# Two PSUM banks of a searched attention network: the output projection and the input and final transposes change places

### Which function is being tuned?

```python
    def _L1_ffn_ref(inputs, ew, act_w, We, be, Wq, Wk, Wv, Wo, ln_g, ln_b):
        ...
        nodes = {-1: inputs}
        lind = 0
        for c in range(NUM_NOD):
            nsrc = min(c + 1, MAX_PREV)
            snode = c - nsrc
            eq, ek, ev = (lind + nsrc - 1, lind, lind + nsrc // 2)
            in_q, in_k, in_v = (c - 1, snode, snode + nsrc // 2)
            q = ew[c, 0] * (nodes[in_q] @ We[eq] + be[eq])
            k = ew[c, 1] * (nodes[in_k] @ We[ek] + be[ek])
            v = ew[c, 2] * (nodes[in_v] @ We[ev] + be[ev])
            o = _mha(q, k, v, Wq[c], Wk[c], Wv[c], Wo[c])
            nodes[c] = act_w[c] * o + q
            lind += nsrc
        out = nodes[NUM_NOD - 1]
        return _layernorm(out, ln_g, ln_b)
    ...
    x = x + jnp.tanh(g_ffn[1]) * _L1_ffn_ref(_layernorm(x, axis=-1), L1_ffn_ew, L1_ffn_act_w, L1_ffn_We, L1_ffn_be, L1_ffn_Wq, L1_ffn_Wk, L1_ffn_Wv, L1_ffn_Wo, L1_ffn_ln_g, L1_ffn_ln_b)
```

### Which lines change?

The output projection and its copy move from bank EVEN to bank ODD. The input transposes and final transposes, with their copies, move from ODD to EVEN. The waits follow: the output projection waits for the v copy of the current slot instead of the qh copy; the transposes wait for the qh copy (or, in the last slots, for the attention copy) instead of the v copy; attend no longer waits for the output's copy, but for the copies of the input or final transposed in the same slot; and the kh projection no longer waits for those.

```diff
@@ def copy_input / copy_final / copy_node (ScalarE)
-                    bank = SCORE + g if g < STREAMS else ODD
+                    bank = SCORE + g if g < STREAMS else EVEN
...
-                    act.activation(fin[:, g % 2, :, :], k.ps[0:S, ODD, :].rearrange("p (b d) -> p b d", b=PAIR), ACT.Copy).then_inc(s["final_copied"], 1)
+                    act.activation(fin[:, g % 2, :, :], k.ps[0:S, EVEN, :].rearrange("p (b d) -> p b d", b=PAIR), ACT.Copy).then_inc(s["final_copied"], 1)
...
-                    with_bias(output_slot(c, st, r * STREAMS + st), EVEN, w.bo, c).then_inc(s["node_done"], 1)
+                    with_bias(output_slot(c, st, r * STREAMS + st), ODD, w.bo, c).then_inc(s["node_done"], 1)
@@ def transpose_input / transpose_final (TensorE)
-                        bank, source = ODD, xn[:, :, :]
+                        bank, source = EVEN, xn[:, :, :]
...
-                            mm = pe.transpose(k.ps[0:S, ODD, b * D + a * P:b * D + (a + 1) * P], last[:, g % 2, a, b * S:(b + 1) * S], k.ident[:, :])
+                            mm = pe.transpose(k.ps[0:S, EVEN, b * D + a * P:b * D + (a + 1) * P], last[:, g % 2, a, b * S:(b + 1) * S], k.ident[:, :])
...
-                def odd_free(t):
-
-                    pe.wait_ge(s["v_copied"], min(t + 1, ITEMS))
+                def even_free(t):
+
+                    if t < ITEMS:
+                        pe.wait_ge(s["qh_copied"], t + 1)
+                    else:
+                        pe.wait_ge(s["att_copied"], min(t - 2, ITEMS))
@@ def project (TensorE)
-                    if m - 1 in input_at:
-                        pe.wait_ge(s["input_copied"], input_at[m - 1] + 1)
-                    if m - 1 in final_at:
-                        pe.wait_ge(s["final_copied"], final_at[m - 1] + 1)
@@ def project_out (TensorE)
-                    pe.wait_ge(s["qh_copied"], min(m + 4, ITEMS))
+                    pe.wait_ge(s["v_copied"], min(m + 4, ITEMS))
...
-                            pe.matmul(k.ps[:, EVEN, a * PS:(a + 1) * PS], w.wq[:, c, i, cut], node_q[:, i, :], start=i == 0, stop=False)
+                            pe.matmul(k.ps[:, ODD, a * PS:(a + 1) * PS], w.wq[:, c, i, cut], node_q[:, i, :], start=i == 0, stop=False)
...
-                            mm = pe.matmul(k.ps[:, EVEN, a * PS:(a + 1) * PS], w.wo[:, c, i, cut], att_t[:, i, :], start=False, stop=i == DC - 1)
+                            mm = pe.matmul(k.ps[:, ODD, a * PS:(a + 1) * PS], w.wo[:, c, i, cut], att_t[:, i, :], start=False, stop=i == DC - 1)
@@ def attend (TensorE)
-                        pe.wait_ge(s["node_done"], m)
+                    if m + 2 in input_at:
+                        pe.wait_ge(s["input_copied"], input_at[m + 2] + 1)
+                    if m + 2 in final_at:
+                        pe.wait_ge(s["final_copied"], final_at[m + 2] + 1)
@@ the slots
                     if t in input_at:
-                        odd_free(t)
+                        even_free(t)
                         transpose_input(input_at[t])
                     if t in final_at:
-                        odd_free(t)
+                        even_free(t)
```

### What does the profiler show before the change?

How to read it: one execution, slowest core, us unless ns; L and a number is a source line. 1 busy time by engine, 2 the same in 40 slices (tenths; PEclk the granted TensorE clock), 3 DMA queues, 4 the chain that set the end, 5 groups by cost and what they waited for, 6 DMA issues and landing times. The chain is left out here.

```text
span 3081.7 us, 61001 instructions
## 1 busy us (share of the span) xinstructions
PE 2949.5 (96%) x23332; PEld 2265.5 (74%) x23332; DVE 2023.7 (66%) x4378; ACT 1456.3 (47%) x2845; POOL 649.1 (21%) x952
## 2 busy tenths in 40 slices
PE   8996999989899999999999999799999999899999
PEld 7873656567699999999999999566666666556444
DVE  5773111148677888878787887566666666589664
ACT  3431111126455555555555555466666666546100
POOL 4565000046100230013021200221212112036000
PEclk9998999999899999999999999899999999999999
DMA  9643232259300000000000000100000000337100
GB/s 298 210 124 105 82 123 103 75 168 285 103 1 2 1 2 2 1 1 2 1 1 2 2 1 2 32 17 22 17 21 22 17 22 17 100 103 235 50 14 21
DMA packets 79536, 185.46 MB, mean 60 GB/s; under 512 B 12981, under 2 KB 23202, under 8 KB 78916
## 3 DMA queue, kind: packets, MB, share of 16 engines
q1 hardware_dynamic: 62708, 141.50, 14.6%
q10 hardware_dynamic: 10208, 25.30, 2.7%
q0 software_dynamic: 6336, 14.76, 1.8%
HBM read 150.26 MB, written 27.79 MB: 58 GB/s over the span
## 5 line engine op out<-in xcount | busy, mean ns | idle before, releaser
L2853 ACT ACTIVATE probs<-probs,neg_top 112x375 f32<-112x375 f32 x512 | 281.7, 599 | 12.8 <-DVE neg_top L2776 11.7
L2776 DVE CUSTOM_DVE_ANT_0 probs<-ps,add 112x375 f32<-112x375 f32 x512 | 250.2, 546 | 55.7 <-PE ps L2927 54.7
L1727 DVE TENSOR_TENSOR hidden<-gated,ps 128x512 f32<-128x512 f32 x64 | 44.0, 688 | 298.8 <-PE ps L1770 298.8
L2783 DVE COPY probs_t<-ps 125x336 f32<-125x336 f32 x256 | 129.0, 504 | 151.3 <-PE ps L2954 151.3
L2954 PE MATMUL ps<-ident,probs 112*125 112x112 f32 x1536 | 222.5, 281 | 2.8 <-DVE probs_t L2783 2.8
L2335 DVE TENSOR_REDUCE top<-ps 112x16 f32<-112x1792 f32 x96 | 194.2, 2023 | 45.3 <-PE ps L2574 45.2
L2954 PEld LDWEIGHTS ps<-ident,probs 112*125 112x125 f32 x1536 | 189.7, 188 | 30.7 <-issue 18.9
L3397 PE MATMUL ps<-we,xn_t 128*128 128x512 f32 x448 | 201.5, 613 | 1.5 <-PEq L846 0.9
L2351 DVE TENSOR_TENSOR probs<-probs,inv_sum 112x1792 f32<-112x1792 f32 x96 | 198.1, 2064 | 3.3
L2347 DVE TENSOR_REDUCE row_sum<-probs 112x16 f32<-112x1792 f32 x96 | 193.9, 2020 | 4.3 <-ACT probs L2459 4.3
L2339 DVE TENSOR_TENSOR probs<-ps,top 112x1792 f32<-112x1792 f32 x96 | 194.3, 2024 | 3.3
(11 more groups left out here) (452 smaller groups left out, 6318.0 us busy)
## 6 DMA issues: line engine op xcount, KB each, us to landing
ctx_t<-in_ctx_T_dram SPq DMA_DIRECT2D x96, 375.0 KB, 5.1
ctx_sb<-in_ctx_dram ACTq DMA_DIRECT2D x64, 384.0 KB, 4.4
ctx_sb<-in_ctx_dram SPq DMA_DIRECT2D x32, 384.0 KB, 8.7
ctx_sb<-in_ctx_T_dram SPq DMA_DIRECT2D x32, 375.0 KB, 3.0
queue<-zeros SPq DMA_DIRECT2D x32, 256.0 KB, 5.2
rows<-queue SPq DMA_DIRECT2D x16, 512.0 KB, 5.0
outputs<-out SPq DMA_DIRECT2D x16, 512.0 KB, 2.9
mask_in<-in_mask_BxSxS_fk_dram SPq DMA_DIRECT2D x16, 328.1 KB, 9.2
```

Source lines behind the costliest of these rows:

```text
L2776: dve.tensor_tensor_reduce(out=probs[:, u, h, :], in0=k.ps[0:S, SCORE + h, 0:L], in1=add[:, j % 2, :], scale=1.0, scalar=BIG, op0=ALU.add, ...
L2853: act.activation(probs[:, u, h, :], probs[:, u, h, :], ACT.Exp, bias=neg_top[:, u, h:h + 1], scale=-1.0).then_inc(s["probs_done"], 1)
```

### How long did it take before?

| what | value |
|---|---|
| median of 3 runs | 3084.53 us (3083.53 to 3086.95) |
| the profiled execution | 3083.53 us, its span 3081.7 us |
| mean granted TensorE clock | 0.977 |
| searched network, 836 to 1912 us: TensorE matmul busy | 1070.33 of 1076.00 us, granted clock 1.00 |
| the same stretch: VectorE, ScalarE, GpSimd busy | 862.91, 593.71, 141.40 us |
| x96 VectorE copies of v (L2328) | 66.4 us busy, 692 ns each |

### Did it help?

The kernel now needs 0.65% more time.

The changed kernel took 3106.02 us (median of 4 runs, 3103.05 to 3109.33) where the kernel before, run beside it, took 3084.05 us (3083.53 to 3086.95): a ratio of 1.0065, 95% interval 1.0053 to 1.0078, so 0.65% slower. Its profiled execution took 3097.54 us, with a span of 3095.7 us at a mean granted TensorE clock of 0.976. Over all executions on record, with those made beside the experiments, 19 of the changed kernel average 3104.5 us (3097.4 to 3109.3) and 25 of the kernel before 3085.4 us (3077.5 to 3091.8), 19 us less.

What follows compares the result with a forecast made beforehand. TensorE was taken to set the pace through the searched network, so only what it waits for or executes counts. 3084.5 + 18.6 - 5.6 = 3097.5, taken as 3097 us; range 3088 to 3102 for 8 in 10.

Steps and rivals of the forecast that it cites:

- The main cause: Ordinary slots: the output projection's first weight load waits for the v copy, 0.27 us later in 69 slots, 18.6 us lost.
- The time given back: 24 slots with input or final transposes: these stop waiting for the v copy, 2.8 + 2.8 = 5.6 us returned.
- The waits dropped ahead of attend and of the kh projection: Attend and kh projection: the removed waits cost nothing today, so dropping them returns nothing.
- the 0.5 us taken off for the shorter list: Attend: a lighter PE instruction stream may return a little, so 3097.5 us was taken as 3097.
- The strongest rival: Ordinary slots: later load hides behind running transposes, projection loses nothing, 5.6 us return in full: 3079 us; no separate chance given.
- The step that failed: Whole network: the sum 3084.5 + 18.6 - 5.6 = 3097.5 us, with no term for the tail.

### Why the prediction had the cause right and the time too low

**The main cause: the output projection waits for the v copy in every ordinary slot.** The prediction said that in a slot without input or final transposes the projection's first weight load would start only after VectorE has copied v, and priced this at 0.27 us in 69 slots, 18.6 us. The changed kernel shows the load 0.07 us after the copy's end, and slots of 11.70 us instead of 11.42: 0.285 us, 19.7 us in all. With the copy cut from 0.69 to 0.42 us (one batch of each pair left uncopied) and nothing else altered, the slots went back to 11.44 us and the kernel to 3083.7 us, a ratio of 0.9993 (0.9981 to 1.0005) to the kernel before. With the wait alone put into the kernel before, its banks untouched, the slots took 11.745 us and the kernel 3108.3 us, 1.0069 times the kernel before, where the wait stood last in the projection's list; one place earlier it cost more, 11.86 us a slot and 3119.5 us. With six of the sixteen score matmuls moved into the gap, the ordinary slots lengthened by 0.28 us less than those that have no exposed wait. So the wait makes the loss; nothing in the slots shows a further effect of the bank in which the output is accumulated. This step was right.

The projection has to wait for a copy of other data because it writes its two blocks of 128x224 over columns of the bank in which v (112x512) still lies. The Trainium skill, page "PSUM — Partial Sum Buffer", section "PSUM bank collisions raise a hardware error", asks that PSUM be guarded by bank and quadrant of partitions, not by address; here the addresses overlap as well. No run here leaves such a guard out.

**The time given back.** The prediction said that the 24 blocks of input and final transposes that share a slot with a v copy would stop waiting for the v copy and return 5.6 us. They load before the copy has ended, and their slots shrink from 12.035 to 11.80 and from 12.07 to 11.84 us: 12 x 0.235 + 12 x 0.23 = 5.6 us. Right.

**The waits dropped ahead of attend and of the kh projection.** The prediction held them to be worth nothing, with perhaps a little back from the shorter list of waits. With the copy halved the ordinary slot takes 11.44 us, no less than the 11.42 of before; nothing came back. Worth nothing was right; the 0.5 us taken off for the shorter list was not.

**The strongest rival**, that the later load would hide behind the transposes still running and the time fall to 3079 us, is refuted by the 0.25 us for which the weight loader stands idle in each of the 69 ordinary slots, and by their 11.70 us.

**The step that failed: the sum was closed too early.** It held only the slots with a v copy, put the time behind them at nothing without a reason, and named only the qh copy as what the moved transposes need, where those in the last slots need the attention copy. Behind those slots comes the network's tail, about 28 us in which the last items run out and TensorE waits for others between its blocks. It grew from 28.05 to 31.39 us in one pair of profiles and from 28.04 to 31.30 in the other. Of these 3.3 us, 0.3 are the exposed wait of the last ordinary slot, already among the 69. About 0.4 is a term of the change itself: one block of final transposes, which had run while TensorE waited for the copy of the attention result, now shares that result's bank and runs only behind the copy, 0.38 us ahead of the projection. The last 2.7 us are TensorE at the 1.2 GHz level: in 4 us of the tail the granted clock is 0.50, and eight transposes take 1.74 us instead of 0.98. With the v copy halved, and so with the same tail at clock 1.00, it took 28.44 us. The prediction's other term was a little small: 0.27 us for the wait, where 0.285 was measured, is 1.1 us over 69 slots.

The low clock in the tail is not a plain consequence of the swapped banks. It stood in both profiles of the changed kernel, in its variant with the score matmuls divided, and in the kernel before with the v wait added at the end of the projection's list, which has the old banks (a tail of 30.25 us). It was absent from both profiles of the kernel before, from the kernel before with that wait one place earlier (a tail of 28.47 us), and from the changed kernel with the v copy halved. Ahead of the fall the changed kernel's matmuls were busy 2.68 and then 2.27 of 4.00 us; with the v copy halved they were busy 2.40 and 2.18, and the clock stayed. Why it fell in one and not in the other is open. The Trainium skill, page "TensorE: Matmul & The Clock Gate", section "What's actually happening", states two levels, the lower one after idle time. The granted 1.00 and 0.50 of this tail agree on the levels. On the fall the profiles are divided, as just said.

**The account.** From the first v copy to the last final transpose the network took 1121.9 and 1122.1 us before, 1139.3 and 1139.3 us after: 17.3 us more, made of 19.7 for the exposed wait, -5.6 given back, 0.4 for the final transposes of the tail and 2.7 for its low clock, together 17.2. In these four profiles everything behind it is equal to 0.2 us (1134.4 to 1134.6). The measured ratio of 1.0065 is 20 us, with an interval of 16 to 24, so 17.3 fit it; the medians differ by 22, and the averages of all executions on record, 19 and 25, by 19. What lies beyond 17 us is not explained by anything found in the network. The stages ahead of the network, which the change does not touch, ended between 821.8 and 830.3 us in the two profiles of either kernel, in no order of kernels. This shift accounts for nearly all of the difference between two spans of one kernel, and the later of the two came with the lower clock ahead of the network each time (37 and 48 us of clock not granted in the changed kernel, 37 and 44 in the kernel before, length times missing share).

**The range was too narrow for that.** It stopped at 3102 us, below the lowest of the four times; of all 19 executions of the changed kernel on record three lie under it, the profiled one among them. At the time there were three runs of the kernel before, within 3.4 us; later ones went from 3077.5 to 3091.8 us. With the term of the wait at its measured size, the tail's 3.1 us in it and the 0.5 us not taken off, the sum would have been 3084.5 + 17.2 = 3101.7 us. The step from there to the median of 3106.0 is of the size by which the stages ahead of the network vary, but no run shows that this is what it is.

### What carries over to other kernels?

When a tile moves to another bank, list for each place in the order of the work which copy it now stands behind, and subtract the end of that copy from the start of the first weight load, not of the matmul: 0.27 us read off two rows was 0.285 us in each slot. Then carry the sum past the steady slots into the tail of the pipeline, where the same list of waits meets an engine that is already idle. And measure a stage by its own period (v copy to v copy), which repeated to 0.01 us here while whole executions differed by several us.

### What did the runs show of the hardware that was not expected?

- What a wait costs depends on the list of waits in which it stands. With a v wait added as the third of four waits, ahead of one long satisfied, the weight load came 0.22 us after the v copy's end, and 0.11 us with the two exchanged; the slots took 11.86 and 11.745 us. In the changed kernel, where the v wait is the second of three and also stands ahead of that one, it came after 0.07 us. The Trainium skill, page "Perfetto Trace Analysis", section "Identifying Dependency Chains", says that an instruction with several waits may get instructions ahead of it that hold the additional ones; that would fit a cost by number and place, though the profile does not show such instructions.
- Dividing a block of sixteen 32-row score matmuls in two parts, with 128-row matmuls between them, lengthened slots without an exposed wait by 0.55 us (11.80 to 12.35). The two parts themselves took 0.58 + 0.78 us against 0.98 us.
- Halving the columns of a VectorE copy out of PSUM (112x512 to 112x256) took it from 0.69 to 0.42 us, not to half.
